# Haar block on one core: chunk means with PSUM destinations, an excitation inside the fusion, and a first y_lo in the slot before

### Which function is being tuned?

```python
ll, lh, hl, hh = haar_dwt(x)                       # each (8, 256, 80, 80)
fused = relu(bn(conv1x1(concat(ll, lh, hl, hh), fusion_w, fusion_b)))   # 1024 -> 256
sp_in = concat(mean(fused, channels), max(fused, channels))
spatial_out = sigmoid(conv7x7(sp_in, sa_w)) * fused
mlp = lambda p: ca_w2 @ relu(ca_w1 @ p)            # 256 -> 16 -> 256
ch_map = sigmoid(mlp(mean(spatial_out, h, w)) + mlp(max(spatial_out, h, w)))
projected = relu(bn(conv1x1(ch_map * spatial_out, proj_w, proj_b)))     # 256 -> 1024
out = haar_idwt(projected split in four) + x
```

### What was edited?

- The chunk means write their (unused) elementwise copy to the PSUM tensor `pm` instead of to the `relu` tiles as bf16. Their waits for the butterflies go, a wait for `across_ready` comes, and the first of a slot's two chunks is summed before `x_upper`, the second where both were.
- The relu of the hidden layer also writes the sum of its two columns (`hid_sum`), excite multiplies that one column, and ScalarE's sigmoid reads PSUM; VectorE's `logit` reduce goes. Excite is issued between the second and third quarter of fusion half 0 of phase 7.
- The first tile's `y_lo` of an image is made by VectorE in phase 6, ahead of `butterflies(s, 1)`. ScalarE's `y_hi` of it comes ahead of `x_upper`.
- In phase 0 VectorE turns the sums right after `butterflies(s, 0)`, into a part of `sigb`.
- The pool reduces come right after `butterflies(s, 0)` of phase 6.
- TensorE's waits for the low projection weights and the MLP's weights move from before slot 1 to their first use.

```diff
         part = sb("part", [P, 2, CT, NCH])
         pool = sb("pool", [P, CT, 2])
         hid = sb("hid", [HID, 2])
-        logit = sb("logit", [P, CT])
+        hid_sum = sb("hid_sum", [HID, 1])
         ch = sb("ch", [P, CT])
 
 
...
         mx = sd[:, 0, 0:PXM]
         turned = sd[:, 1, 0:PXM]
         turned_sum = sd[:, 0, PXM:2 * PXM]
+        turned_last = sigb[:, 4 * GROUP:4 * GROUP + PXM]
 
 
         eye_pad = relu[0:W2, 0, 0:W2 + 2 * PAD]
         taps = relu[0:W2, 1, 0:NK * KS]
-        junk = relu[:, :, :].rearrange("p a b -> p (a b)").bitcast(BF16)[:, 0:CPX]
 
 
 
...
         pf = [ctx.enter_context(nc.psum_tensor(f"pf{j}", [P, 512], F32)) for j in range(2)]
         pm = ctx.enter_context(nc.psum_tensor("pm", [P, 1024], F32))
         across_sum = pm[0:NPX // GROUP // 2, 0:2 * P]
+        junk = pm[:, 0:CPX]
         conv = pm[0:H2, 512:512 + W2]
         across = pm[0:NPX // GROUP // 2, 512:512 + 2 * P]
         squeezed = pm[0:HID, 512:514]
-        excited = pm[:, 516:516 + 2 * CT]
+        excited = pm[:, 516:516 + CT]
 
         w_landed = sem("w_landed")
         pw_landed = sem("pw_landed")
...
                 for i in range(CT):
                     mm = pe.transpose(pm[0:HID, 640 + i * P:640 + (i + 1) * P], m2[:, i, :], ident[:, :])
                 mm.then_inc(mlp_psum, 1)
-                pe.wait_ge(wplo_ready, 4)
-                pe.wait_ge(mlp_ready, 2)
 
             pe.wait_ge(wflo_ready, 4)
             pe.wait_ge(ones_ready, 1)
...
                                            start=(kt == 0 and m == 0), stop=(kt == CT - 1 and m == 2))
                     mm.then_inc(p_psum, 1)
 
+            def excite_channels(s):
+                pe.wait_ge(hid_ready, s.nb + 1)
+                need(pe, ch_ready, s.nb)
+                for i in range(CT):
+                    mm = pe.matmul(excited[:, i:i + 1], excite[:, i * P:(i + 1) * P], hid_sum[:, :],
+                                   start=True, stop=True)
+                mm.then_inc(logit_psum, 1)
+
             def fusion(s, i):
                 n_px = px_of(s.k)
                 pe.wait_ge(xlo_ready[i], s.k + 1)
                 xh, xl = (v[:, i, 0:4 * n_px].rearrange("p (s y e w) -> p s y e w", s=2, e=2, w=W2)
                           for v in (x_hi, x_lo))
                 for q in range(4):
+                    if s.phase == LAST and i == 0 and q == 2:
+                        excite_channels(s)
                     for o in range(CT):
                         if i == 0 and q == 0:
                             need(pe, f_ready, CT * (s.k - 1) + o + 1)
...
             def body(s):
                 if s.a:
                     fusion(s, 0)
-                if s.phase == LAST:
-                    pe.wait_ge(hid_ready, s.nb + 1)
-                    for i in range(CT):
-                        mm = pe.matmul(excited[:, 2 * i:2 * i + 2], excite[:, i * P:(i + 1) * P], hid[:, :],
-                                       start=True, stop=True)
-                    mm.then_inc(logit_psum, 1)
-                elif s.c:
+                if s.phase == LAST and not s.a:
+                    excite_channels(s)
+                if s.c_is_first:
+                    pe.wait_ge(wplo_ready, 4)
+                if s.c and s.phase != LAST:
                     pe.wait_ge(lo_ready, CT * (s.kc + 1))
                     project(s, 0)
                 if s.a:
                     fusion(s, 1)
                 if s.phase == 0:
+                    pe.wait_ge(mlp_ready, 2)
                     pe.wait_ge(blockmax_ready, s.k)
                     pe.wait_ge(blocksum_ready, s.k)
                     for to, blocks in ((across_sum, blocksum), (across, blockmax)):
...
             def relus(s, i):
                 g = 2 * s.kc + i
                 n_px = px_of(s.kc)
-                if i == 1 and s.phase and s.phase - 1 in GATED:
-                    act.wait_ge(csum_done, CT * (NCH * s.nb + GATED[s.phase - 1][1] + 1))
                 for n, j in enumerate((LH, HH)):
                     act.wait_ge(p_psum, 4 * g + 1 + 2 * n)
                     need(act, sd_ready, 4 * g - 2 + 2 * n)
                     nc.scalar.activation(relu[:, n, 0:n_px], pp[j][:, 0:n_px], ACT.Relu,
                                          bias=bias2[:, j * CT + i:j * CT + i + 1]).then_inc(r_ready, 1)
 
-            def chunk_means(s, c):
+            def chunk_means(s, hand):
+
+                c = GATED[s.phase - 1][hand]
                 act.wait_ge(mult_done, CT * (NCH * s.nb + c + 1))
+                act.wait_ge(across_ready, 2 * (s.nb + 1))
                 need(act, pool_ready, 2 * s.nb)
-                need(act, sd_ready, 8 * s.kc + 4)
                 for i in range(CT):
                     need(act, csum_done, CT * (NCH * s.nb + c) + i)
                     nc.scalar.activation(junk, fused[:, i, ring_px(s.nb, c * CPX, CPX)],
...
             def body(s):
                 if s.phase == LAST:
                     act.wait_ge(hid_psum, s.nb + 1)
-                    nc.scalar.activation(hid[:, :], squeezed, ACT.Relu).then_inc(hid_ready, 1)
+                    nc.scalar.activation(hid[:, :], squeezed, ACT.Relu, accum_out=hid_sum[:, :]).then_inc(hid_ready, 1)
+                if s.phase == LAST:
+                    act.wait_ge(logit_psum, s.nb + 1)
+                    if s.c and not s.c_is_first:
+                        act.wait_ge(lo_ready, CT * s.kc)
+                    nc.scalar.activation(ch[:, :], excited, ACT.Sigmoid).then_inc(ch_ready, 1)
+                    act.wait_ge(ch_ready, s.nb + 1)
+                    upper(s.kc)
+                means_due = s.phase is not None and s.phase - 1 in GATED
+                if means_due:
+                    chunk_means(s, 0)
                 if s.load_next:
                     x_upper(s.k + 1, 0)
-                if s.phase == LAST:
-                    act.wait_ge(logit_ready, s.nb + 1)
-                    nc.scalar.activation(ch[:, :], logit[:, :], ACT.Sigmoid).then_inc(ch_ready, 1)
-                    act.wait_ge(ch_ready, s.nb + 1)
-                    upper(s.kc)
-                elif s.c:
+                if s.c and s.phase != LAST:
                     relus(s, 0)
                 if s.c_next and not s.next_is_first and s.phase != LAST:
                     upper(s.kn)
-                for c in GATED.get(s.phase - 1, ()) if s.phase else ():
-                    chunk_means(s, c)
+                if means_due:
+                    chunk_means(s, 1)
                 if s.a:
-                    if s.phase == LAST and s.c:
+                    if s.phase == LAST:
                         act.wait_ge(lo_ready, CT * (s.kc + 1))
                     for o in range(CT):
                         act.wait_ge(f_psum, CT * s.k + o + 1)
...
                 block, px, n = span_of(s.k - 1)
                 blocks = -(-n // GROUP)
                 dve.wait_ge(sm_ready, s.k)
-                if s.c:
-                    need(dve, cell_ready, 4 * s.kc if s.phase == LAST else 4 * s.kc + 2)
+                if s.phase == 0:
+                    to = turned_last
+                    need(dve, mult_done, CT * NCH * s.nb)
+                else:
+                    to = turned_sum
+                    if s.c:
+                        need(dve, cell_ready, 4 * s.kc if s.phase == LAST else 4 * s.kc + 2)
                 need(dve, blocksum_ready, s.k - 1)
-                nc.vector.transpose(turned_sum[:, 0:blocks * GROUP], sm[:, 0:blocks * GROUP]).then_inc(sum_turned, 1)
+                nc.vector.transpose(to[:, 0:blocks * GROUP], sm[:, 0:blocks * GROUP]).then_inc(sum_turned, 1)
                 dve.wait_ge(sum_turned, s.k)
                 need(dve, across_psum, (s.k - 1) // TILES)
                 nc.vector.tensor_reduce(blocksum[:, block:block + blocks],
-                                        turned_sum[:, 0:blocks * GROUP].rearrange("p (n c) -> p n c", c=GROUP),
+                                        to[:, 0:blocks * GROUP].rearrange("p (n c) -> p n c", c=GROUP),
                                         AX.X, ALU.add).then_inc(blocksum_ready, 1)
 
             def spatial_maps(s):
...
                                             groups.rearrange("p (h a j) -> p h j a", h=2, j=GROUP),
                                             AX.X, op).then_inc(across_ready, 1)
 
+            def pool_chunks(s):
+                dve.wait_ge(csum_done, CT * NCH * (s.nb + 1))
+                dve.wait_ge(mult_done, CT * NCH * (s.nb + 1))
+                nc.vector.tensor_reduce(pool[:, :, 0], part[:, 0, :, :], AX.X, ALU.add).then_inc(pool_ready, 1)
+                nc.vector.tensor_reduce(pool[:, :, 1], part[:, 1, :, :], AX.X, ALU.max).then_inc(pool_ready, 1)
+
             def body(s):
                 ahead = s.phase == LAST
-                if ahead:
-                    if s.c and not s.c_is_first and not adding(s.kc - 1, 1):
-                        residual(dve, nc.vector, s.kc - 1, 1, 0, added_v)
```

(26 more changed lines are left out.)

### What does the profiler show before the change?

The page is one execution under the profiler, slowest core; times in us unless marked ns, Lnnn a source line. Parts: engine busy times, 40 slices in busy tenths (PEclk is TensorE's granted clock), DMA queues, the critical chain, the costliest instruction groups (busy, mean ns, idle before and its releaser), DMA issues. The chain is left out here.

```text
span 2502.4 us, 30155 instructions
## 1 busy us (share of the span) xinstructions
PE 2328.4 (93%) x11109; PEld 2046.7 (82%) x11109; DVE 2191.4 (88%) x2844; ACT 1072.3 (43%) x1413; POOL 387.6 (15%) x345
## 2 busy tenths in 40 slices
PE   5999899999999999998999999999999999976886
PEld 4787789897888889887898878988898888955765
DVE  4877888898889988898888988899888998888998
ACT  2445544354344544454443544445434554323222
POOL 0010111111111111111111111111111111122333
PEclk8999999999999999999999999999999999988999
DMA  3455699998999999999999999999999999986687
GB/s 133 167 173 195 184 286 287 279 303 256 281 291 275 282 270 279 277 296 261 280 288 283 290 256 281 290 272 292 256 281 290 283 291 258 250 289 244 244 285 280
DMA packets 112615, 660.54 MB, mean 264 GB/s; under 512 B 17682, under 2 KB 18772, under 8 KB 112212
## 3 DMA queue, kind: packets, MB, share of 16 engines
q1 hardware_dynamic: 86260, 488.21, 51.3%
q0 software_dynamic: 26208, 170.41, 36.9%
HBM read 448.24 MB, written 210.33 MB: 263 GB/s over the span
## 5 line engine op out<-in xcount | busy, mean ns | idle before, releaser
L493 PE MATMUL pp<-y_hi,wp_hi 128*128 128x480 f32 (+1 forms) x1792 | 678.0, 378 | 81.3 <-DVE y_lo L816 43.2
L507 PE MATMUL pf<-x_hi,wf_hi 128*128 128x480 f32 (+1 forms) x1792 | 672.7, 375 | 33.4 <-DVE x_lo L736 14.4
L493 PE MATMUL pp<-y_lo,wp_hi 128*128 128x480 f32 (+1 forms) x1792 | 670.4, 374 | 0.0
L493 PE MATMUL pp<-y_hi,wp_lo 128*128 128x480 f32 (+1 forms) x1792 | 668.9, 373 | 0.0
L507 PE MATMUL pf<-x_hi,wf_lo 128*128 128x480 f32 (+1 forms) x1792 | 668.4, 373 | 0.0
L507 PE MATMUL pf<-x_lo,wf_hi 128*128 128x480 f32 (+1 forms) x1792 | 668.2, 373 | 0.0
L571 ACT ACTIVATE x_hi<-xin 128x1920 fp32r<-128x1920 f32 (+1 forms) x224 | 419.8, 1875 | 544.7 <-PE pf L507 536.7
L736 DVE TENSOR_TENSOR x_lo<-xin,x_hi 128x1920 fp32r<-128x1920 f32 (+1 forms) x224 | 461.5, 2061 | 192.6 <-ACT x_hi L571 192.4
L601 ACT ACTIVATE relu<-pp,t 128x480 f32<-128x480 f32 (+1 forms) x448 | 284.3, 642 | 413.5 <-PE pp L493 369.1
L493 PEld LDWEIGHTS pp<-y_hi,wp_hi 128*128 128x128 f32 x1792 | 341.1, 190 | 142.2 <-DVE y_lo L816 59.1
L793 DVE SCALAR_TENSOR_TENSOR xre<-sd,both 128x960 f32<-128x960 f32 (+1 forms) x364 | 410.2, 1169 | 6.5
(11 more groups left out here) (89 smaller groups left out, 1169.8 us busy)
## 6 DMA issues: line engine op xcount, KB each, us to landing
xin<-in_x_dram SPq DMA_DIRECT2D x160, 960.0 KB, 7.6
out_dram<-xre SPq DMA_DIRECT2D x160, 960.0 KB, 5.9
xre<-in_x_dram POOLq DMA_DIRECT2D x130, 960.0 KB, 9.5
xin<-in_x_dram SPq DMA_DIRECT2D x64, 800.0 KB, 7.5
out_dram<-xre SPq DMA_DIRECT2D x64, 800.0 KB, 5.4
xre<-in_x_dram POOLq DMA_DIRECT2D x52, 800.0 KB, 9.5
xre<-in_x_dram SPq DMA_DIRECT2D x30, 960.0 KB, 6.6
sigb<-sig_scratch SPq DMA_DIRECT2D x56, 400.0 KB, 7.9
```

The costliest lines, as they stand in the source:

```text
L493: mm = pe.matmul(pp[j][:, 0:n_px], w[:, kt, cols], y[:, s.pc, kt, 0:n_px], start=(kt == 0 and m == 0), stop=(kt == CT - 1 and m == 2))
L507: mm = pe.matmul(pf[o][:, 0:n_px].rearrange("p (y w) -> p y w", w=W2), w[:, i, q, o * P:(o + 1) * P], v[:, q % 2, :, q // 2, :], start=(i ...
```

### How long did it take before?

| | value |
|---|---|
| time, median of 3 | 2507.8 us (2505.55 to 2510.87) |
| the profiled execution's own time | 2504.51 us |
| its span in the trace | 2502.4 us |
| TensorE matmul busy | 2328.4 us, 93% |
| VectorE busy | 2191.4 us, 88% |
| ScalarE busy | 1072.3 us, 43% |
| GpSimd busy | 387.6 us, 15% |
| mean granted TensorE clock | 0.982 |

### What was expected?

TensorE is nearly always busy, VectorE close behind, and VectorE's idle 4.3 us at each image's attention bounds what both recover. Gains 23 + 7 + 3 + 2 - 3 = 32 us make 2476 us, between 2461 and 2493.

### Did it help?

Change in run time: -1.6%.

| | before | changed |
|---|---|---|
| time, median | 2509.34 us | 2469.31 us (2465.62 to 2470.86, 4 runs) |
| ratio | | 0.9843, 95% interval 0.9825 to 0.986 |
| span of the profiled execution | 2502.4 us | 2468.7 us |
| VectorE busy | 2191.4 us | 2185.0 us |

The kernel is 40.0 us (1.6%) faster by the medians; the two profiled spans differ by 33.7 us.

The account below looks back on a forecast made before the run.

Parts of the forecast that it names:

- The pool wait should go: Before the squeeze: chunk means sent to PSUM precede the butterflies' end, removing TensorE's pool wait (13.0 us over the run).
- VectorE's idle time of 4.3 us an image bounds the gain around the attention: Around channel attention: VectorE's idle 4.3 us bounds both engines' recovery; 3.3 taken, 23 us over 7 images.
- VectorE's work itself stays (only a 0.15 us reduce leaves): Around channel attention: VectorE's work was to stay, apart from one 0.15 us reduce.
- excite and y_lo as a full partner: Before the first projection: excite inside the fusion starts y_hi about 4 us earlier; TensorE's 2.71 us stand counted within 23.
- Block sums, 7 us: TensorE's block-sum waits: without the 6.3 us longest, put before any projection, 8.7 us remain; early turning takes 7.
- Projection weights, 3 of 6.2 us because VectorE is busy with the bands: First slots: TensorE's 6.2 us wait for low projection weights leaves, but VectorE is busy there, so 3 us gained.
- ScalarE's reordering costs 3 us: ScalarE's changed order was to cost 3 us back from the gain.
- tail and less waiting for fused give 2: The run's tail and shorter waits for fused were together to give 2 us.
- The strongest way to slower: VectorE's early y_lo waits on a chain 3 us late per image: net loss some 20 us, 2520; slower overall 0.05.

### Why was the prediction right in direction and range, and where its terms were off?

2476 us was forecast with 2461 to 2493; 2469.3 was measured. The gain was forecast as 32 us and measured as 40.0. Its largest part, and so the main cause, is the chunk means with their destination in PSUM, their place ahead of other work and the pooling made early from them: with these alone put back the kernel took 2485.7 us, 16.4 more. TensorE's later waits for weights at the start (9 to 14 us) and the early block sums (9.6 us) make up most of the rest; the second layer with the early `y_lo` gives 0.7 us. These are differences of medians, uncertain by some 4 to 6 us each.

- **"The pool wait should go", since the means need no relu tile any more: right.** In the kernel before, ScalarE stood 7.43 us for VectorE's butterflies before the last means of an image; in the changed one they follow VectorE's multiplications. TensorE's wait for the pool fell from 13.0 to 0.8 us, and that for `fused`, which ScalarE had been making late behind the means, from 12.6 to 3.0. The means run in 0.84 us instead of 0.87. The Trainium skill ("ScalarE: Activation LUTs", step-by-step section) states that ScalarE writes faster to PSUM than to SBUF; the trace agrees, with 840 ns against 872 ns a chunk, though the type of the copy changed too. ScalarE is busy 44% of the span, and 32 ns a copy is small beside the 7.43 us, so the gain is taken to be the place in the order; destination, order and early pooling were only put back together.
- **VectorE's idle time of 4.3 us an image bounds the gain around the attention, 23 us for means and second layer together: the bound held, the size was too large.** With both put back the kernel took 2486.3 us, 17.0 more by the medians and 20.3 by the ratios to the kernel before run beside it. With the means alone put back TensorE's waits for pool and `fused` came back with 19.2 us in six images, and its waits for butterflies shrank by 11.4: more than half of what is removed comes back at VectorE's next product. From the first to the seventh image VectorE's idle time fell by 14.2 us, 2.4 an image, where 3.3 was taken.
- **"VectorE's work itself stays (only a 0.15 us reduce leaves)": wrong.** In the same six images its busy time fell by 8.7 us, 1.4 an image. 1.0 of it goes with the second layer and the early `y_lo`: the two `y_lo` instructions ran beside GpSimd's sum and took 2.14 us in the image read, and take 1.35 us ahead of it. So the sum of 32 came near the measured 40.0 partly by luck, with terms too large and too small.
- **Both parts were credited in one term, excite and y_lo as a full partner: this step failed.** The 2.71 us wait for the first `y_lo` was read as a loss that goes with it, and 2.71 is that of one image; in six images it was 11.0 us, 1.8 each. `y_hi` did start 3.7 us earlier behind the hidden layer, and `y_lo` did come before the last butterflies, but the wait moved on to the next butterflies. With second layer and y_lo alone put back the kernel took 2470.0 us, 0.7 more: TensorE then stood 1.17 us for y_lo and 1.19 for butterflies, and stands 1.86 us for butterflies with them in place. Making `y_lo` earlier took 1.0 us an image off VectorE's work, but in the image read VectorE then stood 1.12 us for `y_hi` and 1.27 us for GpSimd's sum, where it had stood 1.19 us for `x_hi`. With the excitation put a quarter of a fusion half earlier still, the wait for `y_hi` went, and the next butterflies began 18.4 us behind the hidden layer, as in the changed kernel.
- **Block sums, 7 us: right in mechanism, under-sized, and one row misread.** 9.6 us were measured with them alone put back. The longest wait, 6.3 us, was set aside as that of a first image without projections. The trace has it at 2196 us, in the last image, where no fusion covers it, and the early turning cut it to 2.7 us. The six waits of 1.2 us in the images between went whole; the first image's, 1.6 us, stayed. Against the kernel with late block sums the waits for butterflies grew by only 3.6 us.
- **Projection weights, 3 of 6.2 us because VectorE is busy with the bands: the mis-sized term.** The first image's hidden layer came 9.2 us sooner, and with the weight waits alone put back 9.4 us later again. TensorE's wait for `x_lo` did not grow to take it back (14.4 us before, 14.8 after), so VectorE kept up. What came on top of 6.2 goes with a lower clock: while and after TensorE stood, from 40 to 60 us, the granted clock averaged 0.82 and 0.84 between its two levels of 1.2 and 2.4 GHz, and 1.00 in the kernels without the wait. Up to 1.4 us of it may be the clock between 20 and 40 us, which was low too and varied without the wait. By the Trainium skill ("TensorE: Matmul & The Clock Gate", on what is actually happening), "the default state is throttled, and activity releases the throttle"; the rows from 40 us on agree.
- **ScalarE's reordering costs 3 us, tail and less waiting for fused give 2: no such cost shows.** The stretch behind the seventh image is 1.7 us shorter, and the waits for `fused` fell by 9.6 us, as part of the means' gain.
- **The strongest way to slower, a chain 3 us late at the early y_lo: priced too dear.** VectorE does stand there, 1.12 us, but TensorE does not stand for it as such; that part came out at a gain of 0.7 us, nothing clear, and not at a loss. Its price does not add up either: 20 us more than the 2507.8 us of the kernel before are 2528, not 2520.

### What carries over to other kernels?

When two engines are both near full, removing a wait of the first paid here only as far as the second had idle time or work to give: count the second engine's idle time at the same place, and expect much of the wait to come back at the next product. Then look at what the second engine will wait for once it is earlier; here it was GpSimd's sum. The wait that paid best was one that stalled both engines behind a third one's scratch tile (ScalarE's unused copy in a tile that two stages shared). Before a wait is set aside, look up where it stands in the span.

### What did the runs show of the hardware?

- TensorE's granted clock between 20 and 40 us differed from execution to execution with the same instructions up to there: 0.83 and 0.83 with the means put back, 0.75 and 0.91 with means and second layer put back, 1.00 in the changed kernel. It cost little: the first image's hidden layer stands at 269.6, 268.6 and 268.2 us. From 40 to 60 us it was 1.00 in all six kernels without the weight wait, and in neither of the two with it.
- In steady work too the matmul time of the same six images differed by 6.3 us (0.4%) between the changed kernel and the one with the excitation a quarter earlier, which have the same matmuls, at granted clocks that read 0.99 and 1.00. A difference of that size between two single traces is no evidence for an edit.
- VectorE's two `y_lo` instructions took 1.35 us together while GpSimd was idle and 2.14 us with GpSimd's sum beside them in the kernel before (at 1168.67). That sum of 128x416 took 1.41 us there and 1.09 us in the changed kernel, with no `y_lo` beside it.
